# One comparison for the one-hot operands of four groups, and a first strip that builds nothing beside it

## What was changed

One comparison now covers four groups instead of two (BATCH), with three buffers instead of four (HOTS); the operands of the four groups lie interleaved, so each matmul reads its columns four elements apart. Strip 0 has no building of strip 1 between its products: VectorE's comparisons for strip 1 are queued in its first slot, and TensorE and ScalarE build all 64 groups of strip 1 in its last slot. From strip 1 on VectorE makes operands up to five slots ahead of their slot. The late preparation moves from strip 0 to strip 1, with one more part (the comparison with the group bounds), the first two jobs (projections of tiles 0 and 1) move from slots 54 and 63 to slots 85 and 94, and the first gathered chunk of layer 0 from slot 60 to slot 92. In the preparation, the sum of the weights' magnitudes now follows the whole build of strip 0 on TensorE. The ring of message buffers has 16 places instead of 17.

```diff
-POOL_ADDS = False
-HOTS = 4
-BATCH = 2
-RING = 17
+HOTS = 3
+BATCH = 4
+RING = 16
...
-CHUNKS_FROM, CHUNKS_TO = [60] + [36] * (LAYERS - 1), SLOTS - 22
+CHUNKS_FROM, CHUNKS_TO = [NT + 43] + [36] * (LAYERS - 1), SLOTS - 22
...
-LEAD, LEAD_AT = 6, 3
-WEIGHTS_AT, DEGREES_AT, TOTALS_AT = (14, 24), (22, 27), 40
+LEAD, LEAD_AT = 6, [CHUNKS_FROM[0] - 10] + [3] * (LAYERS - 1)
+HOT_LEAD = 5
+WEIGHTS_AT, DEGREES_AT, TOTALS_AT, FIRST_JOB_AT = (10, 17), (20, 24), 30, NT + 36
...
+    if layer == 0:
+        due[0:2] = [(FIRST_JOB_AT, 0), (FIRST_JOB_AT, 1)]
...
+def hots_at(slot):
+
+    first = NT if slot == NT else slot + HOT_LEAD
+    return [(ahead // NT + 1, g) for ahead in range(first, slot + HOT_LEAD + 1) for g in groups_at(ahead % NT)
+            if NT <= slot and ahead // NT + 1 < NS]
...
-                if layer == 0 and strip.s < NS - 1:
+                if strip.q == 0 and i == NT - 1:
+                    for g in range(SG):
+                        self.count(pe, strip.next(), g)
+                elif layer == 0 and 0 < strip.s < NS - 1:
                     for g in groups_at(i):
                         self.count(pe, strip.next(), g)
...
-                if layer == 0 and strip.s < NS - 1:
+                if strip.q == 0 and i == NT - 1:
+                    for j in range(SG // 2):
+                        self.keep(act, strip.next(), j)
+                elif layer == 0 and 0 < strip.s < NS - 1:
                     for g in groups_at(i):
                         if g % 2:
                             self.keep(act, strip.next(), g // 2)
...
-                if layer == 0 and strip.s < NS - 1:
-                    for g in groups_at(i):
+                if strip.q == 0 and i == 0:
+                    for g in range(SG):
                         self.hot(dve, strip.next(), g)
+                if layer == 0:
+                    for s, g in hots_at(slot):
+                        self.hot(dve, Strip(0, s), g)
...
-                if strip.q == 0:
+                if strip.q == 1:
                     prep.late(dve, i)
...
-        for g in range(SG // 2):
+        pe.wait_ge(self.key_ready, 2)
+        pe.wait_ge(self.copied, 4)
+        turn(2, self.key[1], range(0, 4))
+        turn(3, self.key[1], range(4, 5))
+        for g in range(SG):
             fast.count(pe, Strip(0, 0), g)
         pe.wait_ge(self.abs_done, 1)
...
-        for g in range(SG // 2, SG):
-            fast.count(pe, Strip(0, 0), g)
-        pe.wait_ge(self.key_ready, 2)
-        pe.wait_ge(self.copied, 4)
-        turn(2, self.key[1], range(0, 4))
-        turn(3, self.key[1], range(4, 5))
...
             if it == 3:
-                act.wait_ge(self.weights_in, 16)
-                nc.scalar.activation(self.w_abs, self.w_all, ACT.Abs).then_inc(self.abs_done, 1)
+                copy(2, self.key_more, 0, 4)
+                copy(3, self.key_more, 4, 1)
...
+            if it == 5:
+                act.wait_ge(self.weights_in, 16)
+                nc.scalar.activation(self.w_abs, self.w_all, ACT.Abs).then_inc(self.abs_done, 1)
...
+        if slot == 14:
+            dve.wait_ge(self.copied, 6)
+            for j in range(GD + 1):
+                nc.vector.tensor_scalar(self.cmp[:, j, 0:WC1 * P], sh.key_t[:], float(NT * j), None, ALU.is_ge)
+                last = nc.vector.tensor_scalar(self.cmp[:, j, WC1 * P:], self.key_more, float(NT * j), None, ALU.is_ge)
+            last.then_inc(self.cmp_ready, 1)
```

More of the change, by code:

```diff
@@ L107, in __init__ @@
         self.vec = mem.sb("vec", [P, LAYERS, D])
-        self.key_t = mem.sb("key_t", [P, WC * P], F16)
+        self.key_t = mem.sb("key_t", [P, WC1 * P], F16)
         self.lo_t = mem.sb("lo_t", [P, WC1 * P], F16)
@@ L699, in body @@
                     pe.wait_ge(prep.x_pieces, i // PT + 1)
-                if strip.q == 0 and i == DEGREES_AT[0]:
+                if strip.q == 1 and i == DEGREES_AT[0]:
                     prep.count_from(pe)
-                if strip.q == 0 and i == DEGREES_AT[1]:
+                if strip.q == 1 and i == DEGREES_AT[1]:
                     prep.place_degrees(pe)
-                if strip.q == 0 and i == TOTALS_AT:
+                if strip.q == 1 and i == TOTALS_AT:
                     prep.check_totals(pe)
@@ L765, in body @@
                     sums(Strip(layer, strip.s - 1) if strip.s else Strip(layer - 1, NS - 1))
[L766 to L769, removed]
+                if strip.q == 1 and i == WEIGHTS_AT[0]:
+                    prep.weights_high(act, (0,))
+                if strip.q == 1 and i == WEIGHTS_AT[1]:
+                    prep.weights_high(act, (1, 2, 3))
                 jobs(layer * SLOTS + slot)
@@ L915, in body @@
                 jobs(layer * SLOTS + slot)
-                if strip.q == 0:
+                if strip.q == 1:
                     prep.late(dve, i)
-                for c in (range(LEAD) if slot == LEAD_AT else [c + LEAD for c in chunks_at(layer, slot) if c + LEAD < CH]):
+                for c in (range(LEAD) if slot == LEAD_AT[layer] else [c + LEAD for c in chunks_at(layer, slot) if c + LEAD < CH]):
                     hot_chunk(layer, c)
@@ L1065, in __init__ @@
         self.cmp = work[:, 0:(GD + 1) * WC * P].rearrange("p (j g) -> p j g", j=GD + 1)
-        self.chunk_i = fast.sums_t[:].rearrange("p c k n -> p (c k n)")[:, 0:2 * CH].bitcast(I32)
-        self.chunk_base = fast.sums_g[:].rearrange("p c k n -> p (c k n)")[:, 0:2 * CH].bitcast(F32)
+        self.chunk_i = fast.sums_g[:].rearrange("p c k n -> p (c k n)")[:, 0:2 * CH].bitcast(I32)
+        self.chunk_base = fast.hot_dst[:].rearrange("p b n -> p (b n)")[:, 0:2 * CH].bitcast(F32)
         self.chunk_width = fast.root_t[:].rearrange("p b c k n -> p (b c k n)")[:, 0:2 * CH].bitcast(F32)
@@ L1071, in __init__ @@
         self.gb = fast.res[:, 0:2, :]
-        self.w_abs = fast.hp[:, 0, NT - WL * LAYERS // D:].rearrange("p t c d -> p (t c d)").bitcast(F32)
+        self.key_more = fast.w[:, 1].rearrange("p c s k d -> p (c s k d)")[:, 0:(WC - WC1) * P]
+        self.w_abs = rooms[1][:, 0:2 * LAYERS * WL].bitcast(F32)
         self.w_all = fast.msg[:].rearrange("p r n -> p (r n)")[:, 0:2 * LAYERS * WL].bitcast(F32)
@@ L1186, in gpsimd @@
                                allow_small_or_imprecise_dtypes=True).then_inc(self.made, 1)
[L1187 to L1192, removed]
         pool.wait_ge(self.x_pieces, (PLACE_TILES.stop - 1) // PT + 1)
@@ L1223, in tensor @@
             layer = j // per
-            if j % (2 * per) == 0:
-                pe.wait_ge(self.copied, layer // 2 + 1)
             last = nc.tensor.matmul(self.banks[layer // 2][:, layer % 2 * D:(layer % 2 + 1) * D], sh.ones[:],
@@ L1285, in high @@
             act.wait_ge(self.x_added, it + 1)
-            if it * PT + PT > NT - WL * LAYERS // D:
-                act.wait_ge(self.rows_done, 1)
             nc.scalar.activation(fast.hp[:, 0, self.batch(it), 0, :], self.x_t[:, self.batch(it)],
@@ L1312, in scalar @@
                     fast.keep(act, Strip(0, 0), j)
-            if it == 6:
-                copy(2, sh.key_t, 8, 4)
-                copy(3, sh.key_t, 12, 1)
+            if it == 5:
+                act.wait_ge(self.weights_in, 16)
+                nc.scalar.activation(self.w_abs, self.w_all, ACT.Abs).then_inc(self.abs_done, 1)
     def weights_high(self, act, layers):
@@ L1320, in weights_high @@
         for layer in layers:
+            if layer == 1:
+                act.wait_ge(self.cmp_ready, 1)
             if layer == 2:
@@ L1389, in scale_and_add @@
                                     ALU.mult).then_inc(self.x_scaled, 1)
[L1390 to L1393, removed]
+            dve.wait_ge(self.x_scaled, it + 1)
+            nc.vector.tensor_tensor(xt, xt, self.gb[:, 1:2, :].to_broadcast([P, PT, D]),
+                                    ALU.add).then_inc(self.x_added, 1)
         def low(it):
@@ L1416, in windows @@
                 nc.vector.tensor_scalar(key, rel, float(NT), float(NT * P), ALU.mult, ALU.min).then_inc(self.key_ready, 1)
[L1418 to L1422, removed]
         find_starts()
@@ L1436, in vector @@
                 windows(0)
+            if it == 2:
+                windows(1)
             if it == 3:
@@ L1444, in vector @@
                     fast.hot(dve, Strip(0, 0), g)
[L1445 to L1448, removed]
     def late(self, dve, slot):
@@ L1459, in late @@
             link(nc.vector.tensor_tensor(sh.chunk_dst[:], self.chunk_i, self.chunk_base, ALU.subtract))
-        if slot == 4:
+            link(nc.vector.tensor_tensor(self.inside, sh.chunk_dst[:], self.chunk_width, ALU.is_lt))
+            link(nc.vector.scalar_tensor_tensor(out=self.inside, in0=sh.chunk_dst[:], scalar=0.0, in1=self.inside,
+                                                op0=ALU.is_ge, op1=ALU.mult))
+            link(nc.vector.tensor_reduce(self.chunk_total[:], self.inside, AX_X, ALU.add))
+        if slot == 3:
             dve.wait_ge(self.vec_in, 16)
@@ L1466, in late @@
```

(21 more changed lines are left out.)

## What the kernel has to compute

```python
def _sage_conv(x, src, dst, Wl, bl, Wr, num_nodes):
    msg = x[src]
    agg = jax.ops.segment_sum(msg, dst, num_segments=num_nodes)
    deg = jax.ops.segment_sum(jnp.ones((src.shape[0],), x.dtype), dst, num_segments=num_nodes)
    mean = agg / jnp.maximum(deg, 1.0)[:, None]
    return jnp.einsum('nd,od->no', mean, Wl) + bl + jnp.einsum('nd,od->no', x, Wr)
# layer 0: x = layernorm(x + conv(relu(layernorm(x) * gamma + beta)))
# layers 1 to 3: h = relu(conv(x)); h = relu(conv(h)); x = layernorm(x + conv(h))
```

## Where the time went without the edit

| | before |
|---|---|
| time, median of 3 runs | 2053.78 us |
| profiled execution, own time | 2053.59 us |
| its span in the profile | 2051.8 us |
| PE busy (matmuls) | 1908.0 us, 93% |
| DVE busy | 1058.7 us, 52% |
| ACT busy | 473.9 us, 23% |
| POOL busy | 1311.6 us, 64% |

### Profiler output for the unedited kernel

One profiled execution on the slowest core, in us unless ns is written; L12 is line 12 of the kernel. 1 busy time (PEld: TensorE's weight loads), 2 busy tenths in 40 slices (PEclk: granted clock), 3 DMA queues, 4 the chain that ended last, 5 costly groups with the idle time before them and its releaser, 6 DMA issues.

```text
span 2051.8 us, 54180 instructions
## 1 busy us (share of the span) xinstructions
PE 1908.0 (93%) x22424; PEld 1704.6 (83%) x22424; DVE 1058.7 (52%) x3845; ACT 473.9 (23%) x949; POOL 1311.6 (64%) x1351
## 2 busy tenths in 40 slices
PE   0469999999999799999999899999999999999998
PEld 0258888888888689999999799999999898999997
DVE  8887777777876433333343233433343244444444
ACT  4645444545453100101111000100111011111111
POOL 3037766766664277777774477777773677777771
PEclk9789999999999999999999999999999999999999
DMA  8137557557567566566665556666664676776772
GB/s 276 54 130 247 179 185 242 182 188 249 183 213 250 185 210 244 190 242 247 222 203 213 208 183 243 242 207 225 243 224 161 223 249 216 249 260 224 239 260 60
DMA packets 136176, 433.50 MB, mean 211 GB/s; under 512 B 28128, under 2 KB 85088, under 8 KB 128000
## 3 DMA queue, kind: packets, MB, share of 16 engines
q1 hardware_dynamic: 72528, 256.80, 33.4%
q0 software_dynamic: 63408, 173.23, 27.4%
HBM read 342.17 MB, written 87.75 MB: 210 GB/s over the span
## 4 chain that ended last, share of the span: by engine, by line
PE 83%; DVE 8%; DMA 5%; ACT 2%; issue 1%; POOL 1%; SPq 0%; DVEq 0%; ACTq 0%
PE f_ps_agg L674 57%; PE f_ps_proj L643 12%; PE f_ps_gather L662 8%; PE f_ps_build L584 4%; DMA f_res<-in_x_dram 2%; PE f_ps_root L623 2%; DMA f_msg<-f_h_dram,chunk_src 2%; DVE f_hot_key L607 1%; DVE f_hot_lo L610 1%; ACT f_a L595 1%; ACT f_hp L1280 1%; DMA f_res<-f_x_dram 1%; DVE f_hp L1388 1%; DVE f_hp L1392 0%; DVE p_stats L1371 0%
## 5 line engine op out<-in xcount | busy, mean ns | idle before, releaser
L797 POOL DMA_INDIRECT f_msg<-f_h_dram,chunk_src x1308 | 1275.9, 975 | 617.2 <-issue 298.1
L674 PE MATMUL f_ps_agg<-f_a,f_hp 128*128 128x256 f16 x11760 | 1538.1, 273 | 0.0
L674 PEld LDWEIGHTS f_ps_agg<-f_a,f_hp 128*128 128x128 f16 x11760 | 1052.2, 98 | 101.8
L810 DVE TENSOR_SCALAR f_hot_dst<-iota,chunk_dst 128x82 f16<-128x82 f16 (+38 forms) x1308 | 324.6, 260 | 319.7 <-PE f_ps_gather L662 308.8
L662 PE MATMUL f_ps_gather<-f_hot_dst,f_msg 128*128 128x83 f16 (+40 forms) x6432 | 397.6, 187 | 18.2 <-DMA f_msg<-f_h_dram,chunk_src 16.7
L662 PEld LDWEIGHTS f_ps_gather<-f_hot_dst,f_msg 128*128 128x128 f16 x6432 | 356.7, 97 | 46.0 <-issue 21.2
L595 ACT ACTIVATE f_a<-f_ps_build 128x392 f16<-128x392 f32 x480 | 237.2, 497 | 258.5 <-PE f_ps_build L584 247.6
L584 PE MATMUL f_ps_build<-f_hot_key,f_hot_lo 128*128 128x196 f16 x960 | 201.2, 256 | 76.7 <-DVE f_hot_lo L610 61.8
L828 DVE SCALAR_TENSOR_TENSOR f_y<-f_ps_proj,f_c_sum,vec 128x256 f32<-128x256 f32 x196 | 94.5, 482 | 340.4 <-PE f_ps_proj L643 340.3
L735 ACT ACTIVATE f_root_t<-f_ps_root 128x512 f16<-128x512 f32 x196 | 116.5, 595 | 563.6 <-PE f_ps_root L623 563.5
L584 PEld LDWEIGHTS f_ps_build<-f_hot_key,f_hot_lo 128*128 128x128 f16 x960 | 90.5, 99 | 115.6 <-issue 44.2
(11 more groups left out here) (120 smaller groups left out, 711.7 us busy)
## 6 DMA issues: line engine op xcount, KB each, us to landing
f_a<-f_a_dram SPq DMA_DIRECT2D x45, 3136.0 KB
f_a_dram<-f_a SPq DMA_DIRECT2D x15, 3136.0 KB
f_msg<-f_h_dram,chunk_src POOLq DMA_INDIRECT x1308
f_h_dram<-f_hp SPq DMA_DIRECT2D x147, 128.0 KB
f_hp<-in_x_dram SPq DMA_DIRECT2D x7, 896.0 KB, 13.9
f_h_dram<-f_hp SPq DMA_DIRECT2D x7, 896.0 KB
f_res<-in_x_dram SPq DMA_DIRECT2D x49, 128.0 KB
f_x_dram<-f_res SPq DMA_DIRECT2D x49, 128.0 KB
```

The lines of the kernel that those rows point to most:

```text
L674: last = nc.tensor.matmul(self.ps_agg[:, strip.slot, k, :], self.hp[:, strip.layer % 2, h, part, k * P:(k + 1) * P], self.a_sb[:, strip.sl ...
L797: pool.indirect_dma_start(out=self.msg[:, m % RING, :], out_offset=None, in_=self.h_dram[layer], in_offset=bass.IndirectOffsetOnAxis(ap=sh ...
L810: nc.vector.tensor_scalar(self.hot_dst[:, m % HOT_RING, 0:CHUNK_WIDTH[c]], sh.iota[:, 0:CHUNK_WIDTH[c]], sh.chunk_dst[:, c:c + 1], None, A ...
```

## Expected

VectorE was taken to bound the kernel up to 115 us, then TensorE. Starting strip 1 13 us earlier, less 5 us in it, plus 8 us of operand waits gave 16 us: 2038 us, range 2024 to 2052.

## Measured

Slower: a run takes 2.5% more time than it did.

The changed kernel takes 2106.7 us (median of 4 runs, 2101.77 to 2108.76) against 2053.59 us for the kernel before: a ratio of 1.0248 with a 95% interval of 1.0221 to 1.0276, slower by 53 us, outside the forecast range of 2024 to 2052 us.

What follows compares the result with a forecast made beforehand.

Steps and rivals of the forecast that it cites:

- a second, less likely way to a slower kernel: TensorE reading columns four apart more slowly than two apart, up to 80 us over 960 products; all slower outcomes 0.07.
- letting strip 0 follow the batches: Early part: strip 0 follows the feature batches and ends near 122 us; strip 1 starts near 139 us instead of 152.4.
- The guess of half a clock for that sum: Ahead of strip 0 on TensorE: the sum of the weights' magnitudes perhaps runs at half clock; no separate size given.
- Strip 1 grows from 32.8 to 38 us: Strip 1: VectorE's late preparation now falls into it, so it takes 38 us instead of 32.8, giving 5 us back.
- The steady strips win 8 us: 160 to 560 us: of TensorE's 12.8 us of operand waits, 8 us won by cheaper comparisons and longer lead.
- The sum of 16 us: Whole kernel: 8 us left from the earlier start of strip 1 after its growth, plus 8 us of operand waits.
- VectorE's cheaper comparisons, 70 us of its time: VectorE, 480 pairs: comparisons for four groups cost 0.97 us instead of 1.27, some 70 us, mostly off the path.

## Afterwards

### Why the prediction was wrong

**The main cause.** Interleaving four groups puts the 196 columns that TensorE streams for one group four float16 apart instead of two. Each building matmul then takes 0.17 us of TensorE's chain instead of 0.09, its duration 338 ns instead of 250. Over 960 of them that is 84 us of TensorE's time, and TensorE is the bound in the strips (busy for 400.00 of the 400 us from 200 to 600 us). With the four groups laid out as two interleaved pairs and nothing else changed, the kernel took 2036.7 us, 70 us less than the changed kernel and 1.1% less than the kernel before. With only the streamed operand four apart it took 2102.8 us, with only the loaded one 2040.0 us; the four-group comparison put into the kernel before, with its old schedule, made it 2112.2 us.

**The step that failed.** The prediction sized the change of layout by VectorE alone and carried the building matmul over at its old length, so its sum held nothing for TensorE's slower read. It named that read as a second, less likely way to a slower kernel, at up to 80 us. This was the right mechanism and nearly the right price, with far too small a chance: 0.07 for every way to a slower kernel together. Of the 84 us, 70 us were on the path, 67 of them in strips 2 to 14. The profile before gave no ground for calling it unlikely. Its medians (tile views; minimum, median, maximum) are 250 ns for 196 columns two apart, and for adjacent columns

```profile
L674 PE MATMUL f_ps_agg<-f_a,f_hp x11760: 269/272/421, 90.0 to 2038.4; 128*128 128x256 f16 x200
L623 PE MATMUL f_ps_root<-ident,f_hp x784: 217/219/314, 152.9 to 2038.7; 128*128 128x128 f16 x196
```

These two give 0.41 ns a column, and by them 196 adjacent columns would take 247 ns (an estimate; none were run). So that profile shows only that two apart is all but free. It holds no row at four.

**TensorE waits for operands until VectorE's preparation ends; letting strip 0 follow the batches starts strip 1 13 us earlier.** Right in the times: strip 0 was forecast to end near 122 us and ended at 122.3; strip 1 was to start near 139 us and started at 139.8. The way there was only half right. The wait of 24.0 us for operands is gone, but strip 0 didn't follow the batches of features. TensorE stood idle for 13.2 us until ScalarE had the weights' magnitudes ready at 91.0 us, summed them in 9.8 us, and only then ran all 196 products without a pause, from 100.6 us. The guess of half a clock for that sum was wrong (granted 1.00), and the wait ahead of it wasn't in the prediction. That the end came out at 122 us is in part luck.

**Strip 1 grows from 32.8 to 38 us.** Too small: it took 54.6 us, and 54.4 us with the pairs too, so this isn't the layout's. TensorE waited in it for 9.8 us, against 0.7 us in the kernel before. The longest wait, 4.33 us, ended at 160.5 us, when ScalarE copied counts that had been ready for some time. Ahead of this copy in ScalarE's program stood its part of the late preparation, which had to wait for VectorE's comparison with the group bounds. The change had moved that comparison into this strip. The other two long waits, 1.98 and 2.58 us, are for the first gathered messages (chain of waits, 138 to 192 us):

```profile
156.18 0.34 DVE f_hp L1504
156.52 0.25 DVE f_hp L1505
156.85 1.15 ACT f_w L1332
158.00 2.08 ACT f_hp L1332 x2
160.08 0.39 ACT f_a L604
...
162.55 0.88 PE f_ps_agg L683 x4
...
175.33 0.95 POOL f_msg L812
176.59 11.48 DMA f_msg<-f_h_dram,chunk_src
```

GpSimd starts to gather only when the last weight part is written, which the change moved behind the start of strip 1. The granted clock was at half (1.2 GHz) for some 17 of the 54.6 us, and four products then took up to 0.88 us instead of 0.44: up to 144 us, left over from the burst before the strip, in which TensorE had waited for ScalarE's copies again and again; from 161 to 167.5 us, after the wait of 4.33 us; and from 185 to 191.5 us, around the waits for messages. These fill the strip; how much each costs alone wasn't tried.

**The steady strips win 8 us.** With the pairs, strips 2 to 14 took 469.3 us instead of 492.1: 22.8 us won. The prediction took 8 us of the 12.8 us of waits for one-hot operands that it had read between 160 and 560 us. But these strips are 492 us long, and TensorE was idle for other reasons too. All engines, 200 to 600 us, kernel before and then with the pairs (PE, PEld, DVE, ACT, POOL busy, clock, DMA, GB/s):

```profile
200.00:600.00 400.00, 383.43 (x4566) 340.04 (x4564) 309.41 (x1289) 196.91 (x422) 270.33 (x259) 1.00 0.61 203
```

```profile
200.00:600.00 400.00, 400.00 (x4926) 368.96 (x4924) 314.74 (x1040) 211.07 (x452) 296.49 (x290) 1.00 0.67 224
```

TensorE's 16.6 us of idle time are gone, and 4926 matmuls fit where 4566 did; 16.6 us of 400 would be 20 us over all of these strips, an estimate. The changed kernel is as busy, 400.00 of 400 us, with 4260 matmuls: a full engine that does less. The sum of 16 us without the layout's price came close to the 17 to 21 us measured with the pairs, but by two errors that cancel, strip 1 too short by 16 us and the steady gain too small by 15.

**VectorE's cheaper comparisons, 70 us of its time.** Wrong in size: it added durations that overlap. The two comparisons last 0.34 and 0.28 us in the kernel before, but each instruction starts before the one ahead of it has ended (timeline, start, length; the kernel before, then the changed kernel):

```profile
301.01 0.34 DVE L607 TENSOR_TENSOR f_hot_key<-iota_wide,key_t 128x392 f16<-128x392 f16 x1
301.28 0.28 DVE L610 TENSOR_TENSOR f_hot_lo<-iota_wide,lo_t 128x256 f16<-128x256 f16 x1
301.48 0.47 DVE L874 SCALAR_TENSOR_TENSOR f_hp<-f_res,f_scale,f_hp 128x256 f16<-128x256 f32 x1
```

```profile
299.59 0.57 DVE L616 TENSOR_TENSOR f_hot_key<-iota_wide,key_t 128x784 f16<-128x784 f16 x1 [0.44 <-PE f_ps_build L593]
300.07 0.42 DVE L619 TENSOR_TENSOR f_hot_lo<-iota_wide,lo_t 128x512 f16<-128x512 f16 x1
300.41 0.35 DVE L881 TENSOR_SCALAR f_hp<-f_res,f_scale 128x256 f16<-128x256 f32 x1
```

From start to start a pair of comparisons costs 0.47 us for two groups before (301.01 to 301.48 us) and 0.82 us for four after (299.59 to 300.41 us). That saves 0.12 us for four groups, 29 us in all 240 of them. With the new schedule and the pairs VectorE was busy for 1030.8 us, with the new schedule and the old comparison for 1060.5 us: 30 us, not 70. They were worth nothing in the kernel's time: the new schedule with the old comparison took 2037.7 us against 2055.7 for the kernel before, within the noise the same gain as with four groups in pairs.

### What to carry to other kernels

A layout that makes one engine's instruction cheaper sets how another reads it, so price both sides, the reader's first if it is the bound. Columns two float16 apart cost TensorE next to nothing here, and each of the two further elements of distance added 44 ns to a matmul of 196 columns; interleaving in pairs keeps the one wide comparison and the free read. Price an instruction from the start of one to the start of the next, not by its duration: the overlap made 70 us of 30. Where a reorder empties one stretch, look at what it packs into the next: here 14.6 us won before strip 1 were given back as 20.5 us in it. A wait is also passed on by the order of an engine's program: ScalarE's copy was 4 us late because a preparation step that waited for VectorE stood ahead of it.

### What the runs showed of the hardware

The streamed operand, float16, took 0.09, 0.13 and 0.17 us for 196 columns at 4, 6 and 8 bytes from column to column, with medians of 250, 294 and 338 ns: about 0.22 ns a column for every 2 bytes more. The price grows with the distance and begins no later than at 6 bytes. Only float16 was tried, so whether it goes by bytes or by elements isn't shown.

The Trainium skill, page "SBUF — State Buffer", section "Door 1: The DMA port swizzle (why `[64,N]` ≈ `[32,N]`)", says that SBUF has lines of 16 bytes and that full bandwidth needs two or more accesses to a line, and it gives eight bf16 as the distance up to which a stride is free. Columns 6 or 8 bytes apart have at least two accesses in every line, so by that rule they would be free; these runs show 44 and 88 ns more for TensorE's streamed operand, and the measurement decides.

The weight load of 128 columns took 98, 103 and 113 ns at the same three distances, mostly out of sight behind the running matmul: with only the loaded operand four apart the kernel took 2040.0 us, with neither 2036.7 us. VectorE's comparison took the same time for four interleaved groups (565 ns) as for two interleaved pairs (563 ns), but 821 ns where it wrote pairs six bytes apart, one element in three left out. Its instructions overlap by some 0.08 us: a comparison that lasts 0.42 us is followed by the next start after 0.34 us.
